# The other rows' router over seven steps, X of a blocked inverse at 128x64, and another order in the step

**Profiler page.** The page is one execution under the profiler, slowest core; times in us unless marked ns, Lnnn a source line. Parts: engine busy times, 40 slices in busy tenths (PEclk is TensorE's granted clock), DMA queues, the critical chain, the costliest instruction groups (busy, mean ns, idle before and its releaser), DMA issues. The chain is left out here.

```text
span 516.9 us, 11776 instructions; the slowest of 8 cores (510.4 to 516.9 us)
## 1 busy us (share of the span) xinstructions
PE 434.5 (84%) x4122; PEld 360.4 (70%) x4122; DVE 353.6 (68%) x844; ACT 367.4 (71%) x716; POOL 313.0 (61%) x300
## 2 busy tenths in 40 slices
PE   3516668899678998999899989998999899989765
PEld 1414546697567887887788878887888788878643
DVE  3565742878887877687768766876687668766423
ACT  2843843778965887788778877887788778876530
POOL 2379981557646658675967586758675876735000
PEclk9957955799969997999799979997999799979965
DMA  8957931365527272837281728172817530200000
GB/s 161 258 132 218 164 118 32 90 146 111 156 39 216 44 229 38 209 58 209 58 233 34 219 47 235 33 221 46 236 32 234 134 73 1 42 3 3 0 1 20
DMA packets 19370, 58.60 MB, mean 113 GB/s; under 512 B 2216, under 2 KB 6768, under 8 KB 17264
## 3 DMA queue, kind: packets, MB, share of 16 engines
q1 hardware_dynamic: 14704, 43.16, 27.6%
q0 software_dynamic: 4608, 14.68, 17.3%
HBM read 72.21 MB, written 0.31 MB: 140 GB/s over the span
## 5 line engine op out<-in xcount | busy, mean ns | idle before, releaser
L491 POOL TENSOR_TENSOR expert_lo<-expert_raw,expert_hi 128x512 f16<-128x512 f32 x64 | 72.6, 1156 | 34.5 <-DMA expert_hi<-in_wffn 34.5
L728 ACT CAST BT_XT<-inv_BT_XT 128x512 f16<-128x512 f32 x160 | 86.1, 594 | 7.1 <-PE inv_BT_XT L1450 6.5
L1076 DVE TENSOR_TENSOR neg_P<-inv_B,level_masks 128x512 f16<-128x512 f32 (+1 forms) x112 | 72.5, 647 | 24.7 <-PE inv_B L1424 16.5
L480 POOL TENSOR_TENSOR w_lo<-w_raw,w_hi 128x512 f16<-128x512 f32 x48 | 54.9, 1154 | 7.0 <-DMA w_raw<-in_wattn 7.0
L556 POOL TENSOR_TENSOR y_rms<-y_mean_sq_eps,minus_half 128x4 f32<-128x4 f32 x16 | 18.0, 1126 | 54.7 <-DVE y_mean_sq_eps L1105 54.7
L1450 PE MATMUL inv_BT_XT<-BT_XT,neg_P 128*128 128x256 f16 x256 | 45.4, 308 | 0.0
L517 POOL TENSOR_TENSOR E_incl_strict<-E_incl_strict,small_inputs 128x512 f32<-128x512 f32 x16 | 20.3, 1268 | 41.3 <-DVE E_incl_strict L1038 41.3
L653 ACT ACTIVATE hidden<-expert_ps,b 128x256 f32<-128x256 f32 x64 | 30.3, 473 | 16.6 <-PE expert_ps L1309 14.6
L1006 DVE SCALAR_TENSOR_TENSOR conv<-v_ps,conv_w,conv 128x255 f32<-128x255 f32 (+2 forms) x96 | 41.6, 476 | 0.6
L1006 DVE SCALAR_TENSOR_TENSOR conv<-qk_ps,conv_w,conv 128x255 f32<-128x255 f32 (+2 forms) x96 | 41.5, 475 | 0.1
L551 POOL TENSOR_SCALAR w_out_scaled<-w_out_raw,norm_w 128x512 f32<-128x512 f32 x16 | 25.1, 1568 | 25.2 <-PE z_out_ps L1527 25.2
(11 more groups left out here) (289 smaller groups left out, 1424.2 us busy)
## 6 DMA issues: line engine op xcount, KB each, us to landing
expert_raw<-in_wffn SPq DMA_DIRECT2D x16, 1024.0 KB, 12.1
w_raw<-in_wattn SPq DMA_DIRECT2D x16, 768.0 KB, 7.3
expert_hi<-in_wffn POOLq DMA_DIRECT2D x16, 512.0 KB, 11.7
w_hi<-in_wattn POOLq DMA_DIRECT2D x16, 384.0 KB, 4.7
decay_rows<-decay_scratch SPq DMA_DIRECT2D x16, 256.0 KB, 12.4
w_out_raw<-in_wattn SPq DMA_DIRECT2D x16, 256.0 KB, 5.0
gin_rows<-gin_scratch SPq DMA_DIRECT2D x16, 128.0 KB, 4.8
x_other<-in_x SPq DMA_DIRECT2D x1, 1792.0 KB, 17.8
```

Source lines behind the costliest of these rows:

```text
L480: g.tensor_tensor(wl[:, h % HRING, cols], wraw[:, h % HRAW, cols], wh[:, h % HRING, cols], ALU.subtract).then_inc(s_wlo, 1)
L491: g.tensor_tensor(el[:, u % ERING, cols], eraw[:, u % ERAW, cols], eh[:, u % ERING, cols], ALU.subtract).then_inc(s_elo, 1)
L728: a.copy(XX[(k + 1) % 2][:, 2 * w:2 * w + 2], b_X[:, 2 * w:2 * w + 2]).then_inc(s_X, 1)
L1076: v.tensor_tensor(nP[:, :, 0:wd], b_B[:, :, 0:wd], nmask[:, k:k + 1, 0:wd].to_broadcast([P, 4, wd]), ALU.mult).then_inc(s_nP, 1)
```

**Starting point.**

| | before |
|---|---|
| median of 3 runs | 522.61 us (522.43 to 534.54) |
| profiled execution | 518.69 us, span 516.9 us |
| PE busy | 434.5 us (84%) |
| DVE / ACT / POOL busy | 353.6 / 367.4 / 313.0 us |
| spans of the 8 cores | 510.4 to 516.9 us |
| load of the other rows | 1792.0 KB, 17.8 us |

**Reference program.**

```python
def reference(L0_attn_x, ...):            # x is (8, 256, 256)
    x = L0_attn_x
    xn = _layernorm(x, axis=-1)
    s = _L0_attn_ref(xn, ...)             # below
    g = _silu(_L0_ffn_ref(xn, ...))
    return x + s * g

# attention: 16 key heads, 32 value heads of 128, T = 256
    qkv = x @ W_qkv.T; z = x @ W_z.T
    conv = silu(causal depthwise conv of 4 taps over time)
    q, kk = l2norm(q), l2norm(kk); beta = sigmoid(x @ W_b.T)
    decay = exp(-exp(A_log) * softplus(x @ W_a.T + dt_bias))
    def step(state, inp):
        state = state * d_t
        Sk = einsum('bhi,bhij->bhj', k_t, state)
        state = state + k_t (x) ((v_t - Sk) * b_t)
        o = einsum('bhi,bhij->bhj', q_t, state)
    y = o * silu(z)
    y = y * rsqrt(mean(y * y) + 1e-6) * norm_w
    out = y @ W_out.T

# experts
    probs = softmax(_gelu(x @ rw1) @ rw2)
    wgt, idx = top_k(probs, 2)
    for e in range(8):
        Ye = _gelu(x @ w1[e] + b1[e]) @ w2[e] + b2[e]
        Ce = _gelu(b1[e]) @ w2[e] + b2[e]
        for k in range(2):
            mask = idx[..., k] == e
            active = any(mask)            # over the rows of all eight batches
            out = out + active * wgt[..., k:k + 1] * where(mask, Ye, Ce)
```

**Change tried.** The change has three parts. Each of the seven other pairs is loaded, normalised and put through the router in an odd step of its own, 1 to 13; the normalisation moves from GpSimd to VectorE, and the top two of the other rows are found in step 15. X transposed is kept as 64 columns of the two diagonal blocks stacked, and VectorE unfolds it before the last level. The stages stand in another order within the step on every engine. Scratch tiles that shared the memory of the other rows get their own.

The router of the other rows:

```diff
-CHUNKS = 4
+EARLY = 4
 OWN_STEP = 1
-PAIR_STEP = 1
-PAIR_SLOTS = 9
-ROUTE_STEP = 3
+ROUTE_STEP = 15
...
-        xo = sb("x_other", [P, NTO, H])
+        xo = ring("x_other", 2, [P, NT, H])
...
-        def pair_slot(s, i):
-            return i + 1 if s == PAIR_STEP else None
+        def pair_of(s):
+            p, even = divmod(s + 1, 2)
+            return p if even == 0 and 0 < p < NPAIR else None
...
+            def load_pair(s):
+                p = pair_of(s + 1)
+                if p is not None:
+                    before(sp, s_tr, p - 1)
+                    sp.dma_start(xo[p % 2][:], x_rows[:, NT * p:NT * (p + 1), :]).then_inc(s_xo[p % 2], 16)
...
-            def pair_normed(s, i):
-                p = i + 1 if s == 0 else i + 6
-                if s <= 1 and p < NPAIR:
-                    pool.wait_ge(s_rstd, 2)
-                    for t in range(NT * p, NT * p + NT):
-                        last = g.tensor_scalar(xo[:, t - NT, :], xo[:, t - NT, :], mv[:, t, 0:1], rstd[:, t:t + 1],
-                                               ALU.subtract, ALU.mult)
-                    last.then_inc(s_xn, 1)
+            def pair_rstd(s):
+                p = pair_of(s)
+                if p is not None:
+                    rstd_of(slice(NT * p, NT * (p + 1)), p)
...
             def pair_stats(s):
-                if s == 0:
-                    dve.wait_ge(s_xo, 16)
-                    ln_stats(xo, slice(NT, NTA), 1)
-
-            def pair_logits(s, i):
-                q = pair_slot(s, i)
-                if q is not None and q >= 3:
-                    logits_copy(q - 2)
-
-            def pair_lo(s, i):
-                q = pair_slot(s, i)
-                if q is not None and q < NPAIR:
-                    xT_lo(q)
+                p = pair_of(s)
+                if p is not None:
+                    dve.wait_ge(s_xo[p % 2], 16 * ((p + 1) // 2))
+                    ln_stats(xo[p % 2], slice(NT * p, NT * (p + 1)), p)
+
+            def pair_normed(s):
+                p = pair_of(s)
+                if p is not None:
+                    ready(dve, s_rstd, p)
+                    for t in range(NT):
+                        last = normed(xo[p % 2][:, t, :], xo[p % 2][:, t, :], NT * p + t)
+                    last.then_inc(s_xn, 1)
+
+            def pair_lo(s):
+                p = pair_of(s)
+                if p is not None:
+                    xT_lo(p)
+
+            def pair_logits(s):
+                p = pair_of(s)
+                if p is not None:
+                    logits_copy(p)
 
...
+            def pair_transposes(s):
+                p = pair_of(s)
+                if p is not None:
+                    pe.wait_ge(s_g32, IC * (s // 2 + 1))
+                    transposes(p)
```

X of the inverse:

```diff
+HALF = P // 2
...
-        XX = [sb(f"BT_XT{i}", [P, 4, 2, P], F16) for i in range(2)]
+        XX = [sb(f"BT_XT{i}", [P, 4, P + HALF], F16) for i in range(2)]
+        idst = sb("identity_stacked", [P, HALF], F16)
...
                         ready(act, s_Z[w], x.j * NLEV + k)
-                        a.copy(XX[(k + 1) % 2][:, 2 * w:2 * w + 2], b_X[:, 2 * w:2 * w + 2]).then_inc(s_X, 1)
+                        if k == 1 and w == 0:
+                            spare(act, s_XF, x.j)
+                        a.copy(XX[(k + 1) % 2][:, 2 * w:2 * w + 2], b_X[:, 2 * w:2 * w + 2, 0:P + HALF]).then_inc(s_X, 1)
                 else:
                     for w in range(2):
                         ready(act, s_Z[w], x.j * NLEV + k)
                     if k == NLEV - 2:
-                        dst = XX[(k + 1) % 2][:, :, 1, :]
+                        ins = a.copy(XX[(k + 1) % 2][:, :, P:], b_X[:, :, P:P + HALF])
                     else:
                         spare(act, s_dd[1], x.j, 2)
-                        dst = XF[x.p][:]
-                    a.copy(dst, b_X[:, :, 1, :]).then_inc(s_X, 2)
+                        if x.j == 0:
+                            act.wait_ge(s_cst, 8)
+                        ins = a.copy(XF[x.p][0:HALF, :, HALF:], b_X[0:HALF, :, P + HALF:])
...
+            def unfold(x):
+                dve.wait_ge(s_X, 2 * (x.j * NLEV + NLEV - 1))
+                spare(dve, s_dd[1], x.j, 2)
+                if x.j == 0:
+                    dve.wait_ge(s_cst, 8)
+                done = XX[(NLEV - 1) % 2]
+                v.tensor_copy(XF[x.p][0:HALF, :, 0:HALF], done[0:HALF, :, P:])
+                v.tensor_copy(XF[x.p][HALF:P, :, HALF:], done[HALF:P, :, P:]).then_inc(s_XF, 1)
...
+            v.tensor_tensor(idst[:], ident[:, 0:HALF], ident[:, HALF:P], ALU.add)
...
-                    mm(b_X[:, u, 0, :], id16[:], Ah[x.p][:, u, :], start=(u % 2 == 0), stop=False, skip_group_check=True)
-                    mm(b_X[:, u, 1, :], id16[:], id16[:], start=False, stop=False, skip_group_check=True)
+                    mm(b_X[:, u, 0:P], id16[:], Ah[x.p][:, u, :], start=(u % 2 == 0), stop=False, skip_group_check=True)
+                    mm(b_X[:, u, P:P + HALF], id16[:], idst[:], start=False, stop=False, skip_group_check=True)
...
                         if k == 0:
-                            mm(b_X[:, u, 0, :], nP[:, u, :], Ah[x.p][:, u, :], start=False, stop=False, skip_group_check=True)
-                            last = mm(b_X[:, u, 1, :], nP[:, u, :], id16[:], start=False, stop=False, skip_group_check=True)
+                            mm(b_X[:, u, 0:P], nP[:, u, :], Ah[x.p][:, u, :], start=False, stop=False, skip_group_check=True)
+                            last = mm(b_X[:, u, P:P + HALF], nP[:, u, :], idst[:], start=False, stop=False, skip_group_check=True)
                         elif k < NLEV - 2:
-                            last = mm(b_X[:, u].rearrange("p a t -> p (a t)"), nP[:, u, :], old[:, u].rearrange("p a t -> p (a t)"),
-                                      start=False, stop=False, skip_group_check=True)
+                            last = mm(b_X[:, u, 0:P + HALF], nP[:, u, :], old[:, u], start=False, stop=False, skip_group_check=True)
+                        elif k == NLEV - 2:
+                            last = mm(b_X[:, u, P:P + HALF], nP[:, u, :], old[:, u, P:], start=False, stop=False, skip_group_check=True)
                         else:
-                            cols = width(k)
-                            last = mm(b_X[0:cols, u, 1, :], nP[:, u, 0:cols], old[:, u, 1, :], start=False, stop=(k == NLEV - 1),
+                            last = mm(b_X[0:HALF, u, P + HALF:], nP[:, u, 0:HALF], old[:, u, P:], start=False, stop=True,
                                       skip_group_check=True)
                     last.then_inc(s_Z[w], 1)
...
+                ready(pe, s_XF, x.j)
```

The order of a step on TensorE (GpSimd, ScalarE and VectorE are reordered in the same manner):

```diff
+                at_lag(2, solve, 0)
+                at_lag(0, project_z)
+                at_lag(2, residual, 0)
+                product(s, 0)
+                at_lag(1, level_start)
+                at_lag(2, correct, 0)
+                at_lag(0, project_qk)
+                at_lag(1, level, 0)
+                at_lag(2, cross)
+                product(s, 1)
+                at_lag(1, level, 1)
+                at_lag(0, project_v)
+                product(s, 2)
+                if s == 0:
+                    beta_cols()
+                at_lag(1, level, 2)
+                at_lag(2, solve, 1)
+                product(s, 3)
+                bias_only(s)
+                at_lag(2, residual, 1)
+                at_lag(1, level, 3)
+                hidden(s, 0)
                 counts(s)
                 tail_rows(s)
-                pair_transposes(s, 0)
-                at_lag(0, project_z)
-                product(s, 0)
-                at_lag(2, solve, 0)
-                at_lag(0, project_qk)
-                at_lag(1, level_start)
-                at_lag(2, residual, 0)
-                at_lag(1, level, 0)
-                at_lag(2, correct, 0)
-                pair_transposes(s, 1)
-                at_lag(0, project_v)
-                product(s, 1)
-                at_lag(2, cross)
-                product(s, 2)
-                at_lag(1, level, 1)
-                product(s, 3)
-                pair_logits(s, 0)
-                pair_router(s, 0)
-                pair_logits(s, 1)
-                pair_router(s, 1)
-                pair_transposes(s, 2)
-                pair_logits(s, 2)
-                pair_router(s, 2)
-                pair_transposes(s, 3)
-                if s == 0:
-                    beta_cols()
-                pair_logits(s, 3)
-                at_lag(2, solve, 1)
-                pair_router(s, 3)
-                pair_logits(s, 4)
-                pair_transposes(s, 4)
-                pair_router(s, 4)
-                pair_logits(s, 5)
-                pair_router(s, 5)
-                pair_transposes(s, 5)
-                pair_logits(s, 6)
-                at_lag(1, level, 2)
+                at_lag(2, correct, 1)
                 at_lag(0, square_sums)
-                pair_transposes(s, 6)
-                pair_router(s, 6)
```

(173 more changed lines are left out.)

91 lines of the change are left out of this document (33 added, 58 removed).

**Estimate beforehand.** It took TensorE's issue rate to bound the kernel's middle. The terms, 522.6 - 25 - 6 - 2 - 14 + 10 + 3 = 488.6 us, with some 4 us of early clock regained, gave 484 us; range 468 to 503 us.

**After the run.** Change in run time: +13.4%.

The kernel after takes 594.28 us in the median (588.64 to 599.18) against 523.0 us: ratio 1.134, 95% interval 1.130 to 1.138. It is 13% slower; 484 us had been forecast. In some executions the cores of one die show a lower granted clock and the time is a few per cent longer; medians and ranges count them, the ratios leave them out.

The account below looks back on a forecast made before the run.

Parts of the forecast that it names:

- two half-width copies a step: On VectorE, the added copies that unfold X: said to fit into its idle quarter, with no time counted.
- the new order: First solve right behind the last level, with a copy between: perhaps 0.2 us a step, 3 us added.
- The strongest way to the slower side: Gaps of 1 to 2 us every step lower the clock; 40 us lost, 524 us; slower by over 2%: 0.02.
- the router's burst: Between 52 and 104 us, seven pairs pass one after another; spread over seven steps, 25 us taken back.
- the routing: On VectorE, it leaves the stretch 130 to 156 us, where PE is at 71%: 6 us taken back.
- the load: The 1.8 MB load at the start goes: 2 us taken back.
- 4 us of clock: The early stretch regains some clock once its gaps close: some 4 us.
- the narrow X: X at 64 columns saves TensorE 2048 columns per head: 0.87 us a step, 14 us over 16 heads.
- the pairs' work: Each pair costs TensorE about 1.4 us in a full step: 10 us added in all.
- a busy share of 95%: Steps from 208.8 to 415.6 us: TensorE busy 95% of the time, taken as bound by its issue.
- The gap before the first solve: First solve behind the last level, with a copy between: perhaps 0.2 us a step, 3 us.

Follow-up runs that it names:

- the held-off run: The kernel after with one wait more: GpSimd starts its six back-to-back splits only once VectorE has formed end_decay_scaled; 479.72 us, ratio 0.916 to the kernel before.

**Why the prediction was wrong.**

**The main cause.** The kernel after is 13% slower because its new order on GpSimd puts a run of six splits, 6.7 us without a gap, over VectorE instructions of two kinds: copies from SBUF to SBUF, and products and differences of two SBUF tensors. In most steps the one that meets the run waits until all of it is over. The first of the two copies that unfold X transposed takes 7.38 us instead of 0.21 us in eleven of sixteen steps, 90.2 us in all, and TensorE waits for what lies behind it, 43.0 us at the first solve and 48.7 us at the router's first matmul. One wait added on GpSimd, which moves the same run 3.5 us later onto VectorE instructions that take an operand from PSUM, brings the kernel from 594.3 to 479.7 us. Nothing else was changed, and the long copies and both waits went with it, so the collision accounts for the loss.

**What was not the cause.** With the copies moved to ScalarE the kernel still took 574.7 us, and with X at full width and no copies 580.0 us: beta_scaled, a product of 128x4, then took 4.7 us in the mean. With GpSimd's order alone put back it took 532.1 us. With GpSimd's new order alone put into the kernel before, it took 651.1 us against 522.5 us, and hidden_lo was the victim. The order on GpSimd by itself is enough to lose the time, and which VectorE instruction pays depends on what lies under the run.

**The step that failed** is how the sum priced the new order and the copies. It gave two half-width copies a step nothing, since they "fit into its idle quarter" on VectorE, and the new order 3 us, 0.2 us a step for a copy ahead of the first solve. Work was placed there by busy shares, with the duration of a copy that runs alone, and GpSimd's reordering was put at nothing without a reason. In its place the runs showed a copy of 7.38 us, a gap of up to 6.95 us at the first solve, and a loss that needs no copy: GpSimd's order alone cost 129 us in the kernel before. The strongest way to the slower side named gaps at the first solve, but of 1 to 2 us and behind other causes, and its 524 us was 70 us short.

**How long the wait lasts.** In "SBUF — State Buffer", section "SBUF: two separate sides", the Trainium skill says that a VectorE instruction in a two-port mode or with two SBUF inputs, and a GpSimd instruction that reads SBUF, take a shared port pair as an "exclusive lock": the one that starts first has it "for the whole instruction", and the other fully blocks. The traces agree on who is blocked: beta_scaled and hidden_lo, with two SBUF inputs, were, and so were the copies; instructions with a PSUM operand (neg_P, 647 ns in the mean before, after and, within a nanosecond, in the held-off run) were not. They agree on the length where a VectorE instruction starts under a single GpSimd instruction: hidden_lo then takes 1.49 us and not 7. Over the run of six they show more: VectorE did not get in between GpSimd instructions of about 1.15 us each. But this does not hold for every run: behind each of four splits with no DMA ahead of them it did get in, with 0.84 to 1.10 us for each of three instructions. The long waits mostly start while GpSimd issues a DMA just ahead of the run, some under its first split, and one hidden_lo that started during such an issue took only 1.37 us. What decides between one instruction and the whole run stays open.

**The terms, with the collision out of the way** (the kernel with the held-off run, 479.7 us, against the 484 us forecast; profiled spans 474.5 against 516.9 us):

- The front. 25 us for the router's burst, 6 us for the routing, 2 us for the load and 4 us of clock were taken back. The first solve of all starts at 78.3 us instead of 104.8 us, 26.5 us earlier, and PE is busy for 103.0 of the 130 us from 26 to 156 us instead of 92.9, at a clock of 0.88 instead of 0.78. The mechanism held, though no run sized its four terms apart. Even the slow kernel after had 21.5 us of this.
- From the first solve to the last: 391.8 us before, 378.1 us with the run held off, 490.5 us after. The forecast had 14 us less for the narrow X and 10 us more for the pairs' work.
- The narrow X was mis-sized. With the run held off, X at full width took 482.8 us and narrow X 479.7 us: 3 us where 14 had been counted, or 11 with the 3 us for its copy taken off. The work freed was sized right: 0.84 us of TensorE's time a step against 0.87 forecast. But over twelve steady steps each step got only 0.43 us shorter (24.9 against 25.3 us), with PE busy for 93% and 94% at a clock of 1.00, so a busy share of 95% did not mean that issue alone bounds the step. Which wait took the other half was not traced.
- The clock was missed in the good direction. It had been 0.93 in the full steps before; in the held-off run it is 1.00 from 200 to 400 us. The forecast counted a gain only at the front. With X at full width and the run held off, twelve steps kept PE busy for 286.6 us, against 294.1 us before, although the pairs' work had come in: the clock was worth at least 7.5 us there.
- The gap before the first solve was put at 0.2 us a step; a step of the held-off run shows 0.20 us. What the sum left out is that TensorE had waited 11.0 us in all at this place before, for ScalarE's R_hi, and waits 2.0 us in all now.

So the sum was near for a kernel whose GpSimd run lies elsewhere, but partly by luck: an oversized term for X was offset by gains of clock and at the first solve that it had not counted. It was wrong by 110 us for the kernel as changed.

**What to carry to other kernels.**

When GpSimd's order changes, lay its longest unbroken run, with the DMA issues just ahead of it, over VectorE's timeline and look for copies between SBUF tiles and for operations with two SBUF inputs under it; even one of 128x4 can wait for the whole run. If GpSimd has slack, one semaphore wait that moves the run under VectorE's PSUM work is cheap: here it was worth 115 us. A group whose minimum is 204 ns and whose median is 7.4 us is mostly wait, not work, although the profile counts it as busy.

**What the runs showed of the hardware that was not expected.**

- VectorE was held for the length of a whole run of GpSimd instructions, 7.38 us, and not for one of them (1.15 us), in most steps of the kernel after; in one late step it got in behind each of four. In the kernel before, end_decay_scaled started eleven times under the first of two back-to-back splits, and took some 0.35 us instead of 0.15: it too got in between them.
- Not every GpSimd instruction holds it: in the kernel before fifteen hidden_lo started under y_rms (a power of 128x4 elements, 1.15 us) and took 416 to 427 ns, as those with GpSimd idle did.
- The held copy starts at 313.09 us, while GpSimd issues a DMA, 0.6 us before the first split is recorded at 313.69; a free copy would have ended by then. In the held-off run the same copy took 0.21 us beside the same DMA issue. What already blocks it at that moment stays open; spans on GpSimd are rough.
- In the held-off run the granted clock stood at 1.00 over 200 us, with PE at 93%, where the kernel before had 0.93 with PE at 95%. TensorE was not less idle in total (14.8 us of the 200, against 9.1 us in the same stretch before), but its longest gap was 0.66 us against 1.12 us. That the length of the gaps is the reason was not tested.
